# Attention blocks moved from SBUF to SBUF, with projections and GpSimd's side work spread over the slots

**Profiler page.** The page is one execution under the profiler, slowest core; times in us unless marked ns, Lnnn a source line. Parts: engine busy times, 40 slices in busy tenths (PEclk is TensorE's granted clock), DMA queues, the critical chain, the costliest instruction groups (busy, mean ns, idle before and its releaser), DMA issues.

```text
span 249.0 us, 4982 instructions; the slowest of 8 cores (240.8 to 249.0 us)
## 1 busy us (share of the span) xinstructions
PE 213.6 (86%) x1733; PEld 152.7 (61%) x1733; DVE 153.7 (62%) x391; ACT 162.3 (65%) x380; POOL 89.7 (36%) x88
## 2 busy tenths in 40 slices
PE   6559799999994899993999997969999966999964
PEld 6457486776753566763767674647666543766643
DVE  2573867199847676865269565865568691669024
ACT  2274675488865797775469786967696885597220
POOL 2361413026332024446232238493229622024400
PEclk9999899999999799996799999999999985899989
DMA  6998145725786495949672794979295868630004
GB/s 142 281 347 237 49 134 111 179 84 113 228 200 224 145 228 155 276 136 252 143 194 80 154 311 134 253 155 331 57 285 120 241 148 275 148 110 0 3 0 168
DMA packets 29777, 42.54 MB, mean 171 GB/s; under 512 B 1964, under 2 KB 16312, under 8 KB 29752
## 3 DMA queue, kind: packets, MB, share of 16 engines
q1 hardware_dynamic: 29752, 42.22, 62.0%
HBM read 25.43 MB, written 16.78 MB: 170 GB/s over the span
## 4 chain that ended last, share of the span: by engine, by line
PE 58%; issue 9%; POOL 6%; DMA 5%; DVE 4%; ACT 3%; SPq 0%; DVEq 0%; POOLq 0%; ACTq 0%
PE work L690 22%; PE value L817 10%; PE ring L788 9%; PE score L777 8%; PE ring L690 4%; DMA blocks_t<-moved 3%; DMA moved<-blocks 2%; DVE probs L571 2%; POOL res L327 2%; PE ring L750 2%; POOL attn L342 2%; ACT probs_t L476 1%; ACT probs L466 1%; DVE attn L607 1%; PE score L825 1%
## 5 line engine op out<-in xcount | busy, mean ns | idle before, releaser
L571 DVE CUSTOM_DVE_ANT_0 probs<-score,mask_q 128x512 f32<-128x512 f32 x128 | 80.7, 685 | 51.2 <-PE score L777 44.4
L466 ACT ACTIVATE probs<-probs,top 128x512 f32<-128x512 f32 x128 | 92.0, 723 | 5.4 <-DVE top L571 5.4
L476 ACT COPY probs_t<-ring 128x512 f32<-128x512 f32 x64 | 37.1, 581 | 39.2 <-PE ring L788 39.0
L788 PE MATMUL ring<-identf,probs 128*128 128x128 f32 x288 | 43.3, 296 | 0.5 <-ACT probs L466 0.3
L788 PEld LDWEIGHTS ring<-identf,probs 128*128 128x128 f32 x288 | 33.7, 150 | 14.9 <-issue 9.3
L777 PE MATMUL score<-qk 32*128 32x512 f32 x384 | 31.7, 432 | 9.4 <-DVE top L571 9.4
L586 DVE STREAM_TRANSPOSE blocks<-probs 128x512 f32<-128x512 f32 x56 | 36.4, 687 | 3.3 <-DMA moved<-blocks 3.3
L817 PE MATMUL value<-blocks_t,v_sb 128*32 128x256 f32 x256 | 32.4, 397 | 3.3 <-DMA blocks_t<-moved 3.3
L817 PE MATMUL value<-probs_t,v_sb 128*32 128x256 f32 x256 | 32.4, 398 | 0.0
L777 PEld LDWEIGHTS score<-qk 32*128 32x128 f32 x384 | 16.4, 186 | 21.9 <-issue 17.2
L357 POOL CAST qk<-full 128x512 fp32r<-128x512 f32 x14 | 8.7, 619 | 55.5 <-ACT full L459 55.4
(11 more groups left out here) (118 smaller groups left out, 343.9 us busy)
## 6 DMA issues: line engine op xcount, KB each, us to landing
moved<-blocks SPq DMA_DIRECT2D x28, 512.0 KB, 6.2
blocks_t<-moved SPq DMA_DIRECT2D x56, 256.0 KB, 5.9
x_sb<-in_x_dram SPq DMA_DIRECT2D x12, 256.0 KB, 5.9
probs<-in_L_gnn_Wq_dram SPq DMA_DIRECT2D x2, 512.0 KB, 8.3
probs<-in_L_gnn_Wk_dram SPq DMA_DIRECT2D x1, 1024.0 KB, 11.5
res<-in_adj_dram SPq DMA_DIRECT2D x4, 256.0 KB, 9.7
probs_t<-in_L_gnn_Wv_dram SPq DMA_DIRECT2D x1, 1024.0 KB, 14.7
res<-in_x_dram SPq DMA_DIRECT2D x4, 256.0 KB, 6.2
```

The lines of the kernel that those rows point to most:

```text
L466: act.activation(probs[:, n % 2, j, :], probs[:, n % 2, j, :], ACT.Exp, bias=top[:, n, j:j + 1], scale=-1.0, accum_out=sums[:, n, j:j + 1] ...
L476: act.copy(probs_t[:, (n // 2) % 2, j - 2, :, (n % 2) * P:(n % 2 + 1) * P], ring_bank_of(item)[:, :].rearrange("p (c n) -> p c n", c=T)).t ...
L571: dve.tensor_tensor_reduce(probs[:, n % 2, j, :], score_bank[j][:, :], mask_q[:, n % T, :], -SCALE, POS_MAX, ALU.add, ALU.min, top[:, n, j ...
L788: mm = pe.transpose(to[:, c * P:(c + 1) * P], probs[:, n % 2, j, c * P:(c + 1) * P], identf[:, :])
```

**Timings so far.**

- median of 3 runs: 251.14 us (248.66 to 253.11)
- profiled execution, its own time: 250.8 us
- its span on the slowest core (core 4): 249.0 us; cores 240.8 to 249.0 us
- mean granted TensorE clock: 0.942 to 0.979 over the cores, core 4 0.945
- TensorE (PE) busy: 213.6 us, 86%
- ScalarE (ACT) busy: 162.3 us, 65%
- VectorE (DVE) busy: 153.7 us, 62%
- GpSimd (POOL) busy: 89.7 us, 36%
- DMA: 42.54 MB, 62.0% of 16 engines' span
- HBM: read 25.43 MB, written 16.78 MB

**Reference program.**

```python
# x (16, 512, 512) f32, adj (16, 512, 512) i32, four 512x512 weights, 16 heads of 32
def heads(t):
    return t.reshape(b, s, N_HEADS, D_HEAD).transpose(0, 2, 1, 3)
h = jnp.maximum(_layernorm(x, axis=-1), 0.0)
q = heads(h @ Wq + bq)
k = heads(h @ Wk + bk)
v = heads(h @ Wv + bv)
scores = jnp.einsum('bhqd,bhkd->bhqk', q, k) * scale
scores = jnp.where(mask[:, None] == 0, -jnp.inf, scores)
attn = jax.nn.softmax(scores, axis=-1)
out = jnp.einsum('bhqk,bhkd->bhqd', attn, v)
out = out.transpose(0, 2, 1, 3).reshape(b, s, D_MODEL)
x = x + (out @ Wo + bo)
```

**Change tried.** Heads 0 and 1 of a pair of slots are kept in SBUF in a double-buffered tile, and 16 transfers per pair, one for each pair of source and destination quadrants, bring the blocks straight to blocks_t; the DRAM tensor is gone. GpSimd adds the residual's bias and splits Wo one tile per slot. The projections sit at other slots, and the transpose of the reciprocals (d) comes a slot later, behind the projection's parts on TensorE and at the slot's beginning on ScalarE; at the end of the kernel it comes ahead of the last values. The stores of the first entry are issued after all blocks. In the prologue the tiles are applied in two pairs, the first products take the low weights last, and the second warm-up has 12 products instead of 40.

```diff
--- before.py
+++ after.py
@@ -33,10 +33,10 @@
-WORK_AT = {0: ("q", 1), 1: ("k", 1), 2: ("v", 3), 3: ("q", 2), 4: ("k", 2), 5: ("q", 3), 6: ("k", 3),
-           9: ("q", 4), 10: ("k", 4), 11: ("v", 4), 12: ("v", 5), 13: ("q", 5), 14: ("k", 5), 15: ("v", 6),
-           16: ("v", 7), 17: ("q", 6), 18: ("k", 6), 20: ("q", 7), 21: ("k", 7), 22: ("o", 0), 23: ("o", 1),
-           24: ("o", 2), 25: ("o", 3), 29: ("p", 0), 30: ("p", 1), 31: ("p", 2)}
+WORK_AT = {0: ("q", 1), 1: ("k", 1), 2: ("v", 2), 3: ("v", 3), 4: ("q", 2), 5: ("k", 2), 6: ("q", 3),
+           7: ("k", 3), 10: ("q", 4), 11: ("k", 4), 12: ("v", 4), 13: ("v", 5), 15: ("v", 6), 16: ("v", 7),
+           17: ("q", 5), 18: ("k", 5), 19: ("q", 6), 20: ("k", 6), 21: ("q", 7), 22: ("k", 7), 24: ("o", 0),
+           25: ("o", 1), 27: ("o", 2), 28: ("o", 3), 29: ("p", 0), 30: ("p", 1), 31: ("p", 2)}
 WORK = [("q", 0), ("k", 0)] + [WORK_AT[n] for n in sorted(WORK_AT)]
@@ -46,13 +46,12 @@
...
 BLOCK_HEADS = (0, 1)
-REGIONS = 4
-SIDE_AT = {1: [("v", 0)], 2: [("v", 1), ("v", 2)], 7: [("h", 4), ("h", 5)], 8: [("h", 6), ("h", 7)]}
+SIDE_AT = {2: [("v", 0)], 3: [("v", 1)], 8: [("h", 4), ("h", 5)], 9: [("h", 6), ("h", 7)]}
 for _u in range(UNITS - 1):
-    SIDE_AT.setdefault(4 * _u + 5, []).append(("d", _u))
+    SIDE_AT.setdefault(4 * _u + 6, []).append(("d", _u))
 def ring_order():
@@ -69,14 +68,16 @@
...
 VECTOR_COPIES = (0, 1)
-OUTPUT_WEIGHTS_AT = {18: (0, 1), 19: (2, 3)}
-STATS_AT = {2: (0, 1), 3: (2, 3)}
-APPLY_AT = {4: (0, 1), 5: (2, 3)}
+OUTPUT_WEIGHTS_AT = {20: 0, 21: 1, 22: 2, 23: 3}
+RESIDUAL_AT = {9: 0, 10: 1, 12: 2, 13: 3}
+LAST_RESIDUAL_AT = {26: 0, 27: 1, 28: 2, 29: 3}
+STATS_AT = {4: (0, 1), 5: (2, 3)}
+APPLY_AT = {6: (0, 1), 7: (2, 3)}
 WEIGHTS_HI = {"q": 2, "k": 3, "v": 4}
...
 SPLITS = {"q": 3, "k": 2, "v": 2}
-WARM_UP = (60, 40)
+WARM_UP = (60, 12)
 def build_kernel(nc, x, adj, Wq, bq, Wk, bk, Wv, bv, Wo, bo, out):
@@ -113,8 +114,8 @@
...
         blocks_t = sb("blocks_t", [P, 2, T, 2, T, 2, DH], F32)
-        blocks = sb("blocks", [P, 2, T, T, 2, DH], F32)
-        moved = nc.dram_tensor("moved", (REGIONS, P, T, 2, T * 2 * DH), F32, kind="Internal").ap()
+        blocks = sb("blocks", [P, 2, T, 2, T, 2, DH], F32)
         attn = sb("attn", [P, 2, S], F32)
@@ -160,9 +161,8 @@
...
             sem, ["attn_scaled", "attn_biased", "attn_hi_ready", "attn_ready"])
-        output_hi_done = sem("output_hi_done")
+        output_hi_done, first_applied = map(sem, ["output_hi_done", "first_applied"])
         blocks_ready = sem("blocks_ready")
-        blocks_out = [sem(f"blocks_out{i}") for i in range(2)]
         blocks_in = [[sem(f"blocks_in{i}_{quad}") for quad in range(T)] for i in range(2)]
@@ -268,39 +268,32 @@
...
             for n in range(BLOCK_SLOTS):
-                region = moved[(n // 2) % REGIONS]
-                sp.wait_ge(blocks_ready, len(BLOCK_HEADS) * (n + 1))
-                sp.dma_start(region[:, :, n % 2, :],
-                             blocks[:, n % 2, :, :, :, :].rearrange("p x y h i -> p x (y h i)")).then_inc(
-                                 blocks_out[n % 2], DMA)
+                if n == 16:
+                    sp.wait_ge(mask_ready, 2 * T)
+                    sp.dma_start(staged("o"), Wo.rearrange("(c p) n -> p c n", p=P)).then_inc(w_in["o"], DMA)
                 if n % 2 == 1:
                     pair = n // 2
-                    for sent in blocks_out:
-                        sp.wait_ge(sent, (pair + 1) * DMA)
+                    sp.wait_ge(blocks_ready, len(BLOCK_HEADS) * (n + 1))
                     wait(sp, value_done, pair - 1)
                     for quad in range(T):
-                        quadrant = slice(quad * DH, (quad + 1) * DH)
-                        sp.dma_start(
-                            blocks_t[quadrant, pair % 2, :, :, :, :, :].rearrange("p a s y h i -> p a (s y h i)"),
-                            region[:, quad, :, :].rearrange("(a i) s e -> i a (s e)", a=T)).then_inc(
-                                blocks_in[pair % 2][quad], DMA)
+                        for a in range(T):
+                            sp.dma_start(
+                                blocks_t[quad * DH:(quad + 1) * DH, pair % 2, a, :, :, :, :].rearrange(
+                                    "p s y h i -> p (s y h i)"),
+                                blocks[a * DH:(a + 1) * DH, pair % 2, quad, :, :, :, :].rearrange(
+                                    "p s y h i -> p (s y h i)")).then_inc(blocks_in[pair % 2][quad], DMA)
                 if n == 6:
...
                     load_adj(1)
-                if n == 16:
-                    sp.wait_ge(mask_ready, 2 * T)
-                    sp.dma_start(staged("o"), Wo.rearrange("(c p) n -> p c n", p=P)).then_inc(w_in["o"], DMA)
-                if n == 20:
+                if n == 24:
                     sp.wait_ge(w_split["o"], T)
                     load_residual(1)
-                if n >= 25:
-                    store(0, n - 25)
-            store(0, T - 1)
-            for t in range(T):
-                store(1, t)
+            for b in range(B):
+                for t in range(T):
+                    store(b, t)
             sp.wait_ge(out_stored, B * T * DMA)
@@ -320,12 +313,11 @@
...
                                    ALU.subtract).then_inc(w_split[name], 1)
-            def residual_bias(b, landed, ready):
+            def residual_bias(b, t, landed, ready):
                 pool.wait_ge(bo_in, DMA)
                 pool.wait_ge(landed, T * DMA)
-                for t in range(T):
-                    pool.tensor_tensor(residual(b)[:, t, :], residual(b)[:, t, :], bo_all[:, :],
-                                       ALU.add).then_inc(ready, 1)
+                pool.tensor_tensor(residual(b)[:, t, :], residual(b)[:, t, :], bo_all[:, :],
+                                   ALU.add).then_inc(ready, 1)
             def spread_reciprocals(u):
@@ -379,28 +371,27 @@
...
                     work(WORK_AT[n - 1])
-                if n == 4:
-                    pool.wait_ge(ln_step, (3 * T + 1) + (2 * T + 1))
+                if n == 6:
+                    pool.wait_ge(ln_step, 2 * (2 * T + 1))
                     pool.tensor_tensor(rstd[:, :], var_eps[:, :], minus_half[:, :], ALU.pow).then_inc(rstd_ready, 1)
...
                     attention_tail((n - 7) // T)
-                if n == 11:
-                    residual_bias(0, res_in, res_ready)
+                if n in RESIDUAL_AT:
+                    residual_bias(0, RESIDUAL_AT[n], res_in, res_ready)
                 if n in OUTPUT_WEIGHTS_AT:
+                    c = OUTPUT_WEIGHTS_AT[n]
                     pool.wait_ge(w_in["o"], DMA)
                     pool.wait_ge(work_full, WORK.index(("v", 7)) + 1)
-                    for c in OUTPUT_WEIGHTS_AT[n]:
-                        pool.tensor_copy(w_hi["o"][:, c, :], staged("o")[:, c, :]).then_inc(output_hi_done, 1)
-                    for c in OUTPUT_WEIGHTS_AT[n]:
-                        pool.wait_ge(output_hi_done, c + 1)
-                        pool.tensor_tensor(w_lo["o"][:, c, :], staged("o")[:, c, :], w_hi["o"][:, c, :],
-                                           ALU.subtract).then_inc(w_split["o"], 1)
-                if n == 24:
-                    residual_bias(1, last_res_in, last_res_ready)
+                    pool.tensor_copy(w_hi["o"][:, c, :], staged("o")[:, c, :]).then_inc(output_hi_done, 1)
+                    pool.wait_ge(output_hi_done, c + 1)
+                    pool.tensor_tensor(w_lo["o"][:, c, :], staged("o")[:, c, :], w_hi["o"][:, c, :],
+                                       ALU.subtract).then_inc(w_split["o"], 1)
+                if n in LAST_RESIDUAL_AT:
+                    residual_bias(1, LAST_RESIDUAL_AT[n], last_res_in, last_res_ready)
             work(WORK_AT[SLOTS - 1])
@@ -482,8 +473,9 @@
...
                 act.copy(attn_parts(u // G)[0][:, u % G, :], attn[:, u % 2, :]).then_inc(attn_hi_ready, 1)
-            weights_hi("q")
             for t in range(T):
+                if t == 2:
+                    weights_hi("q")
                 act.wait_ge(h_full, t + 1)
@@ -494,6 +486,9 @@
...
                     work(WORK_AT[n - 1])
+                for item in SIDE_AT.get(n - 1, []):
+                    if item[0] == "d":
+                        side(item)
                 if n > 0:
@@ -501,7 +496,8 @@
...
                 for item in SIDE_AT.get(n, []):
-                    side(item)
+                    if item[0] != "d":
+                        side(item)
                 exponential(n, 2)
@@ -520,7 +516,7 @@
...
             def row_stats(b, tiles):
-                before = b * (3 * T + 1)
+                before = b * (2 * T + 1)
                 if b > 0:
@@ -580,10 +576,13 @@
...
             def transpose_blocks(n):
-                wait(dve, blocks_out[n % 2], n // 2 * DMA)
+                if n > 3 and n % 2 == 0:
+                    for quad in range(T):
```

(66 more changed lines are left out.)

**Predicted.** The prediction took TensorE, busy for 86% of the span, to bound the kernel. Its terms summed to 15.5 us, of which it took two thirds, 10 us, giving 241 us, between 233 and 252.

**Outcome.** The changed kernel takes 242.16 us (240.67 to 243.06, 4 runs) beside 251.06 us (248.66 to 253.11, 4 runs) for the kernel before: 8.9 us less by the medians. The profiled execution took 242.86 us with a span of 241.1 us on core 3; the cores span 236.9 to 241.1 us.

What follows compares the result with a forecast made beforehand.

Steps and rivals of the forecast that it cites:

- the stop in slot 13: At 112 to 117 us, GpSimd's four residual adds precede the reciprocals' spread; adding them singly lets 5.9 us go.
- The splitting of Wo: From 164 to 168 us TensorE stands idle 2.15 us behind it; one chunk per slot should remove them.
- The transfer from SBUF to SBUF: At 198 to 208 us, the blocks' way takes about 12 us instead of 14; perhaps 4 of 6.9 us go.
- The feared other side: 16 transfers touching 32 partitions need over 20 us per pair; the kernel takes 280 us; slower had chance 0.11.
- The tail: At the end, the reciprocal transpose goes ahead of the last values: about 1 us gained.
- The prologue: At the start, low weights put last and fewer warm-up products: 2.5 us gained, against a 2.6 us wait.
- a third off: Over the whole kernel, stops move and clock loss partly returns, so two thirds of 15.5 us are taken: 10 us.

**Why the prediction was right, and where its steps missed.**

The prediction was 241 us with a range of 233 to 252 us; the kernel took 242.16 us instead of 251.06 us. The way and the size of the total were right, but it was a sum in which several errors cancelled, and that they did so was luck.

Below, a slot is one of the kernel's 32 steps (four heads on one tile of query rows), and its length, the median over the 8 cores, is the time from its first maximum on VectorE to the next slot's.

**The main cause of the gain is that TensorE no longer stands still for the spread reciprocals.** Once per four slots GpSimd spreads the reciprocals of the sums (recip_wide) and TensorE transposes them. In the kernel before, the transposes stood ahead of the projection's parts in TensorE's program, and GpSimd came to the spread only behind other work: 5.18 us of residual adds for the stop in slot 13, two chunks of Wo for the one in slot 21. TensorE waited, with the projection behind the transposes. The wait in total on the slowest core, and the two places where it stood longest:

```profile
PE ring L750 <- POOL recip_wide L335: 6.6, 3, 3.9
```

```profile
116.27 1.11 PE L750 MATMUL ring<-identf,recip_wide 128*128 128x128 f32 x4 [3.87 <-POOL recip_wide L335]
...
166.71 0.66 PE L750 MATMUL ring<-identf,recip_wide 128*128 128x128 f32 x4 [2.15 <-POOL recip_wide L335]
```

The changed kernel has no such wait on any core, and slot 13 fell from 10.8 to 4.7 us, about the 5.9 us that the prediction counted for this stop. Two edits bear on it: the adds stand one by one in four slots, and the transposes come a slot later, behind the projection's parts. With the adds alone put back into one slot the kernel took 242.92 us, as the changed kernel does. With both the adds and the transposes put back, and the rest of the change kept, it took 250.17 us, 7.3 us more, and slot 13 took 12.9 us. So the later transposes suffice without dividing the adds. The prediction had the stop and its size, but credited it to the adds alone: it asked only how long the producer is, and left out where the consumer stands in its own queue. That dividing the adds does nothing is not shown either. As an estimate, it might nearly have sufficed too: in the changed kernel the spread is finished 0.8 to 1.6 us after the beginning of slot 13, and in the kernel with both put back TensorE began to wait for it about 0.3 us after that beginning, which would leave a wait of 0.5 to 1.3 us in place of 5.9 us. Divided adds with the earlier transposes were not run.

**The splitting of Wo went the other way.** The prediction expected one chunk per slot to remove 2.2 us of idle time and saw no cost in it. The old stop did go (slot 21 fell from 7.5 to 4.7 us), though not by the chunks alone: with the adds and the transposes put back and Wo still one chunk per slot, slot 21 took 6.0 us. But the last chunk now sits in GpSimd's slot 23 behind an attention tail that itself waits about 4 us for ScalarE, whose part comes only in its slot 24, and the first output projection in TensorE's slot 24 needs that chunk. Every core waits 6.2 to 6.4 us for it. The clock is low with it: a granted 0.50 in the 7 us of the stop and 0.58 in the 6 us after, and the projection's 12 products take 5.26 us where others take 2.75 us, as the chain shows:

```profile
178.91 1.27 POOL wv_lo L391
...
180.22 5.26 PE work L699 x12
...
189.26 2.75 PE work L699 x12
```

Slot 24 takes 15.2 us instead of 6.5 us. With the four chunks one slot earlier and nothing else changed, the kernel took 233.97 us and slot 24 took 7.7 us. This is the largest missed term, 8.7 us lost, and it could be read from the diff by following GpSimd's order from slot to slot; I had only compared lengths of its pieces.

The Trainium skill, in "TensorE: Matmul & The Clock Gate", section "What's actually happening", says that the throttled 1.2 GHz is the default state, that activity releases the 2.4 GHz and idleness brings the low clock back. The trace agrees: the granted clock, 1.00 before, averaged 0.84 over 5 us in which TensorE worked 3.18 us, was 0.50, the 1.2 GHz level, over the next 7 us, in which it worked 1.04 us, averaged 0.58 over 6 us with 5.78 us of work, and was back at 1.00 from 186 us.

**The transfer from SBUF to SBUF, for which the prediction counted 4 us, is worth about 1 us or nothing.** Alone in the kernel before it gave a ratio of 1.0014 (0.997 to 1.0058); with the way through DRAM put back into the changed kernel that took 243.1 us, a ratio of 0.9713 beside 0.967. The step that failed was the price of the stop. Of the 4.3 us for which TensorE was idle from 198 to 208 us, the trace of before puts only 2.4 us down to the blocks, the rest mostly to VectorE's maxima:

```profile
PE value L817 <- DMA blocks_t<-moved: 2.4, 1, 2.4
PE score L777 <- DVE top L571: 1.8, 1, 1.8
```

And it was the chain of one core, the slowest. There TensorE waited 3.3 us in all for blocks_t; on the other cores it was between nothing and 2.4 us. The way of a pair did not become much shorter either. SyncE's issues of two pairs (start, duration):

```profile
138.79 21.39 SPq L280 DMA_DIRECT2D blocks_t<-blocks  x32
```

32 issues in 21.39 us are 0.67 us each, not the 0.43 us of the quadrant loads of before, on which the estimate of "about 12 us" was built (its own terms, 16 times 0.43 us and 6 us, make 12.9 us). 16 of them take 10.7 us, and with the last landing (2.0 us) a pair needs 12.7 us, near the prediction only because the landing was shorter than the 6 us that it took. In slots 14 to 23 two slots take 10.9 us (54.6 us for ten), so the queue is busy nearly all of that time, and yet no wait for it came up. The feared other side, over 20 us per pair, did not come. The DMA traffic fell from 42.54 to 27.88 MB and HBM's from 42.2 to 12.9 MB, and with ratios so near to each other neither bounded the kernel.

The Trainium skill's page "DMA: Bandwidth & Descriptors", section "Anatomy of one DMA — SWDGE (gpsimd) path", gives a fixed cost of about 2.0 us per DMA on GpSimd's path. The 64 KB transfers here, on SyncE's queue, landed 2.0 us after their issue as the median (1.9 to 7.5 us): about the same number on another path; no run here shows GpSimd's.

**The tail was undersized.** The prediction counted 1 us for taking the last transpose of the reciprocals ahead of the last values. With the old order put back the kernel took 245.23 us, and the tail, from the start of slot 31 to the end, took 21.6 instead of 19.1 us on the median core: 2.5 us, and about 3 us by the ratios. Before, the transposes and a copy on ScalarE stood between the last values and the last scaling; now both run under the values. On the slowest core of that run the last products also met a granted clock of 0.64 over 4 us, after 6 us in which TensorE had worked 3.84 us.

**The prologue gave 1.6 us** (start of slot 0 from 26.2 to 24.6 us, medians of the cores) where 2.5 us were counted. The 2.6 us that TensorE waited for the query weights' low part were again those of the slowest core; on the others it was nothing to 3.4 us, with under 1 us on five of them. The wait is gone on all cores now; of the prologue's parts none was run alone.

**Slots 14 to 23 gained 4.8 us** (59.4 to 54.6 us), of which the prediction had named only Wo's 2.2 us. With the way through DRAM back in the changed kernel they take 56.4 us, and with the adds and the transposes back 55.7 us. That accounts for some 2.9 of the 4.8 us, if the two add up; the rest comes from the new places of the projections and of Wo, which were not separated.

Thus the gains came to about 15 us (1.6 + 6.1 + 4.8 + 2.5), near the predicted 15.5 us, though with other sizes inside. From its sum the prediction took a third off, on the general ground that stops move. What in fact arose was one stop, in slot 24, that took 8.7 us. Counted as means over the cores, which add up exactly, the gains of all stretches are 15.9 us and the loss in slot 24 is 8.9 us; the mean span fell by the difference, from 245.3 to 238.2 us. The slowest cores' spans differ by 7.9 us (249.0 and 241.1 us), at nearly the same mean clock (0.945 and 0.943).

**What to carry to other kernels.**

For a wait between two engines that run in order, follow the slot numbers on both sides: what stands ahead of the producer's piece, for whom that waits in turn, and whether the consumer has other work it could do first. A consumer moved one slot later can make a long producer harmless: here it was worth 7.3 us with the four adds in one slot, and with it in place dividing the adds brought nothing that could be measured. One piece moved behind a foreign wait can cost as much (8 us, won back by splitting Wo one slot earlier). Price a stop by its wait on all cores, not by the chain of the slowest one.

**What the runs showed of the hardware that was not expected.**

SyncE needed 0.67 us on average from one issue of a 64 KB transfer between quadrants to the next (32 in 21.39 us), against 4 quadrant loads of 256 KB from DRAM in 1.73 us, 0.43 us each. So the way of a pair was mostly issuing: 16 transfers held the queue for 10.7 us, while each landed in 2.0 us as the median.
